# Six projection passes between attend and scores, with rounding, key copies and start-up reordered, in a transformer block

### What is the reference?

```python
h = concat([cls, patches @ W.T + b]) + pos_embed          # 16 x 37 x 256
n = layernorm(h)
q, k, v = (n @ W_Q + b_Q), (n @ W_K + b_K), (n @ W_V + b_V)   # 16 heads of 64
p = softmax(where(tril, q @ k.T / 8, -100000.0))
h = h + (p @ v) @ W_O + b_O
h = h + relu(layernorm(h) @ quantize(W1).T + b1) @ quantize(W2).T + b2   # 1024 hidden
```

### Which lines change?

In the loop, TensorE now runs the first six passes of the projection of pair j+1 before the scores of pair j (from j = 1). VectorE copies the keys of a half before it sums the probabilities of that half. From pair 2 on ScalarE rounds the pair's weights, and GpSimd only subtracts. At the start, four chunks instead of three are embedded for all tiles before the tiles are finished one by one, the first tile is normalised by VectorE straight from the accumulator, values use more banks, and the order of the work of all engines is shifted to suit. The sums of magnitudes, the gates and the rounding of the feed-forward weights come later. In the feed-forward part four buffers instead of three hold the hidden rows, and a few transposes and passes trade places.

```diff
-EARLY = 3
+EARLY = 4
...
-RELUS = 3
-TOGETHER = (1, PAIRS - 1)
-TILE_AFTER = {1: 2, 4: 3, 5: 4}
-COPY_AFTER = {1: 2, 3: 3, 4: 4}
+RELUS = 4
+TILE_AFTER = {1: 2, 4: 3, 6: 4}
+COPY_AFTER = {1: 2, 3: 3, 5: 4}
...
+            values_weights_lo(0)
             inverse_root(0, rs0)
             inverse_root(1, rs0)
-            values_weights_lo(1, 0)
-            inverse_root(2, rs0)
-            values_weights_lo(1, 1)
-            inverse_root(3, rs0)
-            inverse_root(4, rs0)
+            values_weights_lo(1)
+            for i in range(2, NT):
+                inverse_root(i, rs0)
...
-                if j >= 2:
-                    pool.wait_ge(proj_done, 4 * (j - 1))
-                pool.tensor_copy(wqk_hi[par][:, :], src).then_inc(wqh_done, 1)
-                pool.wait_ge(wqh_done, j + 1)
+                if j < 2:
+                    pool.tensor_copy(wqk_hi[par][:, :], src).then_inc(wqh_done, 1)
+                    pool.wait_ge(wqh_done, j + 1)
+                else:
+                    pool.wait_ge(wqh_late, j - 1)
...
             for j in range(PAIRS):
+                if j < 2:
+                    split_pair(j + 2, j % 2)
                 for h in range(2):
                     differences(j, h)
-                if j < PAIRS - 2:
-                    if j == 0:
-                        pool.wait_ge(ld_wqk, 16)
+                if 2 <= j < PAIRS - 2:
                     split_pair(j + 2, j % 2)
+                if j == 6:
+                    out_weights_lo(3)
                 for h in range(2):
                     divided(j, h)
...
+            def pair_hi(j):
+
+                act.wait_ge(ld_wqk, 16)
+                act.wait_ge(proj_done, 4 * (j - 1))
+                act.activation(wqk_hi[j % 2][:, :], wqk_sb[:, j * KD * 256:(j + 1) * KD * 256],
+                               ACT.Copy).then_inc(wqh_late, 1)
...
+                if i == 0:
+                    dve.wait_ge(h_ready, 1)
+                    dve.tensor_scalar(xn[0:n, t, :], B[0][0:n, 0:DIM], mv[0:n, t, 0:1], w,
+                                      ALU.subtract, ALU.mult).then_inc(xn_first, 1)
...
                 for h in range(2):
+                    if 0 < j < PAIRS - 1:
+                        keys(j + 1, h)
                     sums(j, h)
                     inverse_sums(j, h)
-                    if 0 < j < PAIRS - 1:
-                        keys(j + 1, h)
...
             for j in range(PAIRS - 1):
+                passes = projection(j + 1)
+                if j >= 1:
+                    for _ in range(6):
+                        next(passes)
                 scores(j)
                 if j == 0:
                     finish(values(4))
-                passes = projection(j + 1)
-                for _ in range(12):
+                    pe.wait_ge(abs_done, 2)
+                    pe.wait_ge(v_ready, 7)
+                    mm(TOTAL, ones[:, :], absum[:, :], start=True, stop=True).then_inc(total_done, 1)
+                for _ in range(6 if j else 12):
                     next(passes)
                 if j >= 1:
                     probs_transposed(j - 1)
```

More of the change, by code:

```diff
@@ L187, in vit_block @@
         S_BANK, T_BANK, Z_BANK, J_BANK = B[0:2], B[2:4], B[4:6], B[6:8]
-        V_BANK = [(B[5], B[2], B[3], B[4])[n % 4] for n in range(2 * NT)]
-        TOTAL = B[0][:, 40:42]
+        V_BANK = [B[n] for n in (5, 0, 1, 2, 3, 4, 5, 2, 3, 4)]
+        TOTAL = B[5][:, 0:2]
         XT_BANK = [B[6:8], [B[3], B[5]]]
@@ L210, in vit_block @@
         pow_done, nt_a, rstd_ready = sem("pow_done"), sem("nt_a"), sem("rstd_ready")
-        shift_ready, xn_done, xn_late = sem("shift_ready"), sem("xn_done"), sem("xn_late")
+        shift_ready, xn_first, xn_done, xn_late = sem("shift_ready"), sem("xn_first"), sem("xn_done"), sem("xn_late")
         xt_done = sem("xt_done")
@@ L214, in vit_block @@
         wvh_done, wv_ready, wv_late = sem("wvh_done"), sem("wv_ready"), sem("wv_late")
-        wqh_done, wq_ready = sem("wqh_done"), sem("wq_ready")
+        wqh_done, wqh_late, wq_ready = sem("wqh_done"), sem("wqh_late"), sem("wq_ready")
         abs_done, total_done, gam_done, gate_done, gate_ready = (
@@ L303, in _, with values_weights_lo @@
                                pattern=[[-1, SEQ]], channel_multiplier=1).then_inc(consts_ready, 1)
-            def values_weights_lo(half, k):
+            def values_weights_lo(half):
                 c = slice(half * 512, half * 512 + 512)
-                pool.wait_ge(wvh_done, k + 1)
-                pool.tensor_tensor(wv_lo[:, k, c], wv_sb[:, k, c], wv_hi[:, k, c].bitcast(F32),
+                pool.wait_ge(wvh_done, 1)
+                pool.tensor_tensor(wv_lo[:, 0, c], wv_sb[:, 0, c], wv_hi[:, 0, c].bitcast(F32),
                                    ALU.subtract).then_inc(wv_late, 1)
@@ L315, in inverse_root @@
                 pool.tensor_tensor(rs[0:n, t:t + 1], ve[0:n, t:t + 1], power[0:n, :], ALU.pow).then_inc(pow_done, 1)
+            values_weights_lo(0)
             inverse_root(0, rs0)
             inverse_root(1, rs0)
-            values_weights_lo(1, 0)
-            inverse_root(2, rs0)
-            values_weights_lo(1, 1)
-            inverse_root(3, rs0)
-            inverse_root(4, rs0)
+            values_weights_lo(1)
+            for i in range(2, NT):
+                inverse_root(i, rs0)
             def split_pair(j, par):
                 src = wqk_sb[:, j * KD * 256:(j + 1) * KD * 256]
-                if j >= 2:
-                    pool.wait_ge(proj_done, 4 * (j - 1))
-                pool.tensor_copy(wqk_hi[par][:, :], src).then_inc(wqh_done, 1)
-                pool.wait_ge(wqh_done, j + 1)
+                if j < 2:
[3 more added lines that the diff above has]
+                    pool.wait_ge(wqh_late, j - 1)
                 pool.tensor_tensor(wqk_lo[par][:, :], src, wqk_hi[par][:, :].bitcast(F32),
                                    ALU.subtract).then_inc(wq_ready, 1)
-            pool.wait_ge(shift_ready, NT)
             pool.wait_ge(ld_wqk01, 16)
@@ L342, in _ @@
                 pool.wait_ge(h_ready, i + 1)
-                pool.wait_ge(xn_done, i + 1)
+                if i:
+                    pool.wait_ge(xn_done, i)
+                else:
+                    pool.wait_ge(xn_first, 1)
                 pool.tensor_tensor(h0[0:n, i, :], h0[0:n, i, :], rows[0:n, 0:DIM], ALU.add).then_inc(hb0_ready, 1)
@@ L361, in _ @@
             for j in range(PAIRS):
+                if j < 2:
+                    split_pair(j + 2, j % 2)
                 for h in range(2):
                     differences(j, h)
-                if j < PAIRS - 2:
-                    if j == 0:
-                        pool.wait_ge(ld_wqk, 16)
+                if 2 <= j < PAIRS - 2:
                     split_pair(j + 2, j % 2)
+                if j == 6:
+                    out_weights_lo(3)
                 for h in range(2):
                     divided(j, h)
-                if 2 <= j < 6:
-                    out_weights_lo(j - 2)
+                if j in (2, 4, 5):
+                    out_weights_lo((2, 4, 5).index(j))
             for i in range(NT):
@@ L423, in normalised @@
                 n = TILES[t][1]
-                act.wait_ge(shift_ready, i + 1)
+                act.wait_ge(shift_ready, i)
                 act.wait_ge(h_ready, i + 1)
@@ L444, in _ @@
             inputs_hi(0, PIECE, XWC)
-            for k in range(1, KP):
+            for k in range(1, KP - 1):
                 inputs_hi(k, 0, XWC)
+            inputs_hi(KP - 1, 0, PIECE)
+            inputs_hi(KP - 1, PIECE, XWC)
             act.wait_ge(ld_small, 16)
@@ L449, in _, with values_weights_hi @@
             act.activation(first[0:FIRST, :], first_sb[:, :], ACT.Copy).then_inc(fh_done, 1)
-            for k in range(KD):
+            def values_weights_hi(k):
                 act.wait_ge(ld_wv[k], 16)
                 act.activation(wv_hi[:, k, :], wv_sb[:, k, :], ACT.Copy).then_inc(wvh_done, 1)
+            values_weights_hi(0)
             embedded(0)
+            values_weights_hi(1)
             embedded(1)
-            normalised0(0)
             transposed_hi(act, 0)
-            embedded(2)
             normalised0(1)
             transposed_hi(act, 1)
+            embedded(2)
+            values_out(0)
+            values_out(1)
+            normalised0(2)
             embedded(3)
-            normalised0(2)
-            values_out(0)
+            transposed_hi(act, 2)
             embedded(4)
-            transposed_hi(act, 2)
+            values_out(2)
             normalised0(3)
-            values_out(1)
             normalised0(4)
-            values_out(2)
             transposed_hi(act, 3)
@@ L478, in queries @@
                 act.wait_ge(proj_done, 4 * j + c + 1)
+                if j >= 2 and c == 0:
+                    act.wait_ge(s_done, 2 * j)
                 act.activation(QT[:, c * HALF:(c + 1) * HALF], J_BANK[c][:, 0:HALF], ACT.Identity,
@@ L515, in _ @@
                 values_out(at)
```

(132 more changed lines are left out.)

### Where does the old version spend its time?

How to read it: one execution, slowest core, us unless ns; L and a number is a source line. 1 busy time by engine, 2 the same in 40 slices (tenths; PEclk the granted TensorE clock), 3 DMA queues, 4 the chain that set the end, 5 groups by cost and what they waited for, 6 DMA issues and landing times.

```text
span 120.2 us, 4218 instructions
## 1 busy us (share of the span) xinstructions
PE 114.8 (95%) x1735; PEld 106.2 (88%) x1735; DVE 85.8 (71%) x215; ACT 64.0 (53%) x141; POOL 68.6 (57%) x97
## 2 busy tenths in 40 slices
PE   6989999999999999999999999999999999999990
PEld 6768997789877899999999999999999998999990
DVE  0649987879895898779797979777037898215382
ACT  4368845965035435566666665555230138986740
POOL 6100177399208839799999999646001147899000
PEclk9999999999999999999999999999999999999999
DMA  3899999984556530000000000000000000000014
GB/s 120 262 384 408 423 426 427 421 298 91 121 147 130 134 109 0 5 0 5 5 0 5 5 0 5 5 0 8 0 5 0 0 5 0 0 0 0 5 44 158
DMA packets 3946, 12.52 MB, mean 104 GB/s; under 512 B 914, under 2 KB 1545, under 8 KB 3416
## 3 DMA queue, kind: packets, MB, share of 16 engines
q1 hardware_dynamic: 3730, 11.78, 27.6%
q10 hardware_dynamic: 198, 0.47, 2.0%
HBM read 9.21 MB, written 0.61 MB: 82 GB/s over the span
## 4 chain that ended last, share of the span: by engine, by line
PE 86%; DMA 7%; SPq 2%; DVE 1%; issue 1%; ACT 1%; DVEq 0%
PE bank L942 23%; PE bank L1021 12%; PE bank L857 12%; PE bank L1080 8%; PE bank L1000 7%; PE bank L1065 7%; DMA xw_sb<-in_xw 7%; PE bank L984 5%; PE bank L970 5%; PE bank L823 4%; PE bank L835 2%; SPq L255 2%; ACT xw_hi L441 1%; PE bank L896 1%; DVE xw_lo L577 0%
## 5 line engine op out<-in xcount | busy, mean ns | idle before, releaser
L315 POOL TENSOR_TENSOR rs<-ve,power 128x1 f32<-128x1 f32 (+1 forms) x10 | 6.2, 621 | 27.1 <-DVE ve L607 27.1
L942 PE MATMUL bank<-xn_hi,wqk_hi 128*128 128x296 f32 x64 | 20.4, 319 | 0.0
L942 PE MATMUL bank<-xn_lo,wqk_hi 128*128 128x296 f32 x64 | 19.1, 299 | 0.0
L942 PE MATMUL bank<-xn_hi,wqk_lo 128*128 128x296 f32 x64 | 19.1, 299 | 0.0
L354 POOL TENSOR_TENSOR SM<-SM,top 128x296 f32<-128x296 f32 x16 | 12.0, 770 | 10.5 <-DVE top L733 10.5
L479 ACT ACTIVATE qk<-bank,cols 128x296 f32<-128x296 f32 x16 | 8.1, 508 | 10.5 <-PE bank L942 10.5
L359 POOL TENSOR_TENSOR probs<-probs,rinv 128x296 f32<-128x296 f32 x16 | 12.6, 806 | 1.6 <-DVE rinv L744 1.6
L942 PEld LDWEIGHTS bank<-xn_hi,wqk_hi 128*128 128x128 f32 x64 | 12.0, 188 | 0.6
L857 PE MATMUL bank<-wv_split,xn_hi 128*128 128x512 f32 (+1 forms) x40 | 12.5, 407 | 0.0
L942 PEld LDWEIGHTS bank<-xn_lo,wqk_hi 128*128 128x128 f32 x64 | 12.1, 189 | 0.1
L942 PEld LDWEIGHTS bank<-xn_hi,wqk_lo 128*128 128x128 f32 x64 | 12.0, 188 | 0.0
(11 more groups left out here) (90 smaller groups left out, 330.2 us busy)
## 6 DMA issues: line engine op xcount, KB each, us to landing
xw_sb<-in_xw SPq DMA_DIRECT2D x6, 424.0 KB, 6.3
w_sb<-in_w SPq DMA_DIRECT2D x2, 1024.0 KB, 10.9
wqk_sb<-in_wqk SPq DMA_DIRECT2D x1, 1536.0 KB, 15.3
Vc<-Vt SPq DMA_DIRECT2D x11, 128.0 KB
wv_sb<-in_wv SPq DMA_DIRECT2D x2, 512.0 KB, 7.0
wo_sb<-in_wo SPq DMA_DIRECT2D x1, 1024.0 KB, 18.0
wqk_sb<-in_wqk SPq DMA_DIRECT2D x1, 512.0 KB, 8.1
out<-late SPq DMA_DIRECT2D x4, 128.0 KB, 1.7
```

What stands on the lines that cost most here:

```text
L942: last = mm(J_BANK[half][:, 0:HALF], a[:, w], b[:, k, tok], start=(m == 0), stop=(m == len(terms) - 1))
```

### What were the times without the change?

| | |
|---|---|
| time, median of 3 runs | 122.14 us (121.73 to 122.38) |
| the profiled execution | 122.2 us, span 120.2 us |
| granted TensorE clock, mean | 0.999 of full speed |
| busy: TensorE, VectorE, ScalarE, GpSimd | 114.8, 85.8, 64.0, 68.6 us |
| TensorE's share of the chain that ended last | 86% |

### What did the forecast say?

TensorE, busy 114.8 of 120.2 us, was taken as the bound; -1.1 + 1.4 + 0.3 - 0.3 - 0.1 gave about +0.2 us. Forecast 122.4 us, 8 times in 10 between 121.3 and 123.4.

### Did it help?

Change in run time: +2.6%.

The changed kernel took 124.97 us (124.79 to 125.37) against 122.04 us of the kernel before, run again beside it: a ratio of 1.0257, 95% interval 1.023 to 1.0283. The profiled execution took 125.37 us with a span of 123.6. TensorE is busy for 117.4 us instead of 114.8, with the same 1735 matmuls, and its mean granted clock is 0.983 instead of 0.999.

The account below looks back on a forecast made before the run.

Parts of the forecast that it names:

- the last term of the sum: Feed-forward part and tail: the change was to gain at most 0.1 us there.
- the prediction's sum: Whole kernel: -1.1 + 1.4 + 0.3 - 0.3 - 0.1, about +0.2 us, no change that matters.
- The price of pulling scores and attend apart: Loop, steps 2 to 6: each gets one exit and one entry more, 0.28 us, together 1.4 us lost.
- The waits won: Loop, steps 1, 2, 6 and 7: waits of the scores go, about 1.1 us gained.
- The new wait at the transposes of pair 6: Pair 6: its scores come 0.8 us later, its transposes do not; an estimated 0.3 us of new wait.
- The start: Embedding: one more chunk in breadth fills small waits, some 0.5 us; later first-tile statistics leave 0.3 us of gain.
- the reordered start: Start of the kernel: a danger; the kernel ends slower if this waits a microsecond more.
- the late transposes: A danger: the kernel ends slower if these wait a microsecond more.

### Why was the prediction wrong?

**The main cause.** The kernel lost 2.9 us because it got four instead of three buffers for the hidden rows, at a moment when, with the later transposes, GpSimd had its inputs ready ahead. GpSimd then had five subtractions ready in a row (3.48 us), VectorE's normalisation of the last tile had to stand through all of them (3.02 us instead of 0.95), TensorE waited 1.89 us for that tile, and its clock fell behind the wait. With three buffers put back and everything else of the change left in, the kernel took 122.21 us, level with before (1.0008, interval 0.9992 to 1.0024). With four buffers kept and GpSimd made to wait only until VectorE had done that tile, it took 121.89 us.

**The step that failed** is the last term of the sum: "The feed-forward part and the tail give at most 0.1." It measured 3.3 us the other way, from the first matmul of that part to the end of the span (25.6 us against 22.3). With three buffers put back that stretch took 22.9 us, so 2.7 us came with the fourth buffer; in the other 0.6 TensorE waited 0.76 us for a relu, which three buffers in the new order bring. With four buffers and GpSimd kept back until VectorE was done it took 22.1. The term was given without working, and the fourth buffer had no price. Taken alone it looks like a relief: one wait less for ScalarE. But in the kernel before, ScalarE's wait of 0.46 us for a buffer was what left GpSimd without input at 101.86 us, and that pause let VectorE through. The normalisation already took 0.95 us there, where its four sisters took about 0.41. That was the row to notice: it ended 0.15 us after GpSimd went idle.

The two parts of the 2.7 us can be told apart. From its first feed-forward matmul TensorE took 6.4 us to reach the last tile's transposes in the changed kernel and 5.3 with three buffers, 1.1 more. From there to VectorE's last additions it took 15.7 us and 14.1, so the clock cost about 1.6. All four executions of the changed kernel had a mean granted clock of 0.983 to 0.986; with three buffers none of ten was below 0.997. TensorE had been busy at full clock up to the wait of 1.89 us; it ran at full rate for 1.2 us more, and then its passes of 256 columns came every 0.22 us instead of 0.12, the lower of its two levels (1.2 instead of 2.4 GHz), until about 109 us.

The hold has a fixed end. In all six traces in which VectorE met GpSimd's subtractions, held for one of them or for five, the normalisation ended 0.15 us after the end of a subtraction. Had it gone on slowly beside GpSimd, less would have been left after the longer holds.

The Trainium skill, "SBUF — State Buffer", section "Who interferes with whom", says that VectorE and GpSimd share one pair of ports as an exclusive lock, that operations of this normalisation's kind (tensor_scalar) can take it, and that the second to come blocks until the first has finished. The trace agrees that VectorE blocks and does not merely slow down, by that fixed 0.15 us. It differs on how long: an estimate by that sentence ends the wait with the subtraction in progress, at about 101.5 us, or with the next, at about 102.2; it lasted until 104.23, through five. By the same section an operation with at most one input from SBUF, the engines' shared memory, and outside the faster modes isn't held; the trace agrees: VectorE's subtraction of a full tile's rounded part from the accumulator stayed at 0.41 to 0.43 us while GpSimd worked.

**What the ring needs beside it.** The ring of four buffers alone, put into the kernel before, cost 0.6 us (122.63), none of it in the feed-forward part (22.1 us there against 22.3). With the transposes of the first two tiles also moved three passes later, as the change does, it took 123.75, and 125.17 in the one execution of four in which the clock fell as well. With those transposes moved back in the changed kernel it took 122.11 in spite of four buffers. The later transposes bring VectorE's chain for the last tile, and so GpSimd's inverse root of the variance and its first subtraction, about 0.35 us later against ScalarE's hidden rows: the transposes of the second tile stand 1.62 us before the first feed-forward matmul instead of 1.97. So neither part alone is the cause; the phase decides how many subtractions VectorE stands through. The four traces in which VectorE met a row of subtractions with four buffers fit one reading: VectorE got in where the next subtraction's input had come less than 0.2 us before it began (0.19 and 0.10 us), and was passed over where it had lain ready for 0.28 us or more, six times; the boundary that came within 0.1 us of VectorE's own start is not counted. That is drawn from the rows; no run set that margin by itself.

**The other terms.** With three buffers the rest of the change is level (122.21 us against 121.96, ratio 1.0008), close to the prediction's sum of +0.2 us. That is in part luck, as errors of up to 0.8 us cancelled:

- The price of pulling scores and attend apart was predicted at 0.28 us a step. The undisturbed step went from 5.94 to 6.21 us: 0.27. Right. The Trainium skill, "TensorEngine Tiling (Array Packing)", section "Key Properties", says that a change of the tiling mode drains TensorE. The trace agrees as to a cost: six passes behind attend or behind the scores, whose matmuls are 37x64 and 64x37, take 1.02 us, and six behind the transposes of 101x101 take 0.83.
- The waits won were put at 1.1 us. The scores that had waited, those of pairs 1, 2, 6 and 7, took 3.84 us together before and 2.92 after, so most of it came. Yet from the start of the projection of pair 1 to the end of the transposes of pair 6 the loop lost 1.42 us, where the terms said 0.6. No term held the further 0.38 us that the step of pair 4 lost behind its scores, nor the 0.2 us more that the projection passes around the scores of pair 1 took.
- The new wait at the transposes of pair 6 was estimated at 0.3 us. TensorE stood idle for 0.31 us for GpSimd's division there, but the eight transposes took 1.44 us instead of 0.89, so the wait cost 0.55.
- The start was put at 0.3 us of gain; it gave 0.9 (the projection of pair 1 began at 37.15 instead of 38.06 us). Undersized: the fourth chunk in breadth filled the waits of the embedding. Between 3 and 21 us TensorE had stood idle for 1.0 us, and now it was never idle. The start itself moves by some 0.4 us from trace to trace: that projection began at 37.5 to 38.3 us in the three traces with the old start and at 36.7 to 37.2 in the four with the new.
- Between the loop and the feed-forward part 0.4 us were won that no term held: attend of pair 6 took 1.07 instead of 1.31 us and the first transposes of the second normalisation 0.22 instead of 0.38.
- The feed-forward part took 0.6 us more with three buffers than before, where a gain of 0.1 was counted.

The forecast of about no change was thus wrong by one term that it had dismissed. Its range ended at 123.4 us, and its chance of 0.32 for slower was built on two other dangers: the reordered start, which gained, and the late transposes, which cost the 0.55 us above.

### What carries over to other kernels?

A deeper ring is not free: it lets a producer run ahead, and the consumer's unbroken row can hold a third engine that needs only a gap. Before adding a buffer, look at every instruction that runs beside the consumer, and take one that lasts twice as long as its sisters as a possible sign of such a hold. Where VectorE's work is on TensorE's path and GpSimd's isn't, let GpSimd wait for it: one wait on a semaphore took 3.1 us off here.

### What did the runs show of the hardware?

- VectorE's normalisation of the last tile took 0.41 us with GpSimd kept back and 0.80, 0.95, 1.65, 2.32 and 3.02 us beside GpSimd's subtractions, each time until 0.15 us after one of them had ended. GpSimd's subtractions start 0.69 us apart while VectorE is held, as they do when it isn't, so GpSimd loses nothing by it.
- A wait of TensorE of 1.89 us was followed by the lower clock, in all four executions by their mean clock, and the lower clock cost about 1.6 us beside the 1.1 us by which TensorE came late. A wait of 1.40 us was not followed by it in the profiled execution; in one of the four executions of that kernel the mean clock fell to 0.986.
